# Split weights written once to a DRAM scratch and loaded from there by the later sequences

**Trace summary.** The page is one execution under the profiler, slowest core; times in us unless marked ns, Lnnn a source line. Parts: engine busy times, 40 slices in busy tenths (PEclk is TensorE's granted clock), DMA queues, the critical chain, the costliest instruction groups (busy, mean ns, idle before and its releaser), DMA issues.

```text
span 1818.5 us, 25190 instructions
## 1 busy us (share of the span) xinstructions
PE 1647.5 (91%) x8264; PEld 1370.2 (75%) x8264; DVE 1282.7 (71%) x2544; ACT 986.5 (54%) x1761; POOL 492.9 (27%) x209
## 2 busy tenths in 40 slices
PE   1839899999988989999897989999998999999998
PEld 0737788888666878888775778888866788888887
DVE  6776877767883887776885687776798467666441
ACT  3525556655824556664762555665582555654370
POOL 0022212213352222123342231222434212221342
PEclk9999999999999999999998999999999999999999
DMA  5011111112223111012223111111222211111221
GB/s 215 1 54 65 50 36 59 59 58 82 82 82 112 36 58 57 26 59 92 71 92 123 47 47 36 58 59 59 82 82 93 81 36 52 54 59 47 81 83 68
DMA packets 30804, 122.33 MB, mean 67 GB/s; under 512 B 3409, under 2 KB 3537, under 8 KB 28625
## 3 DMA queue, kind: packets, MB, share of 16 engines
q1 hardware_dynamic: 30672, 120.67, 19.4%
HBM read 116.46 MB, written 4.19 MB: 66 GB/s over the span
## 4 chain that ended last, share of the span: by engine, by line
PE 40%; issue 32%; DVE 12%; POOL 12%; ACT 3%; DVEq 1%; DMA 0%; POOLq 0%; ACTq 0%; SPq 0%
PE bank L921 12%; PE bank L923 12%; PE bank L922 12%; POOL w L362 11%; PE bank L1006 4%; DVE tb L592 2%; DVE prob L765 1%; DVEq L760 1%; DVE act L789 1%; DVE adj L678 1%; ACT prob L481 1%; DVE cand L653 1%; DVE rowmax L756 0%; PE bank L1032 0%; ACT adj L394 0%
## 5 line engine op out<-in xcount | busy, mean ns | idle before, releaser
L362 POOL TENSOR_TENSOR w<-wraw,w 128x1024 fp32r<-128x1024 f32 x192 | 467.8, 2441 | 1194.8 <-ACT w L424 1194.7
L921 PE MATMUL bank<-xT,w 128*128 128x512 f32 (+1 forms) x832 | 316.8, 381 | 11.7 <-DVE xT L717 10.5
L923 PE MATMUL bank<-xT,w 128*128 128x512 f32 (+1 forms) x832 | 310.4, 373 | 0.0
L922 PE MATMUL bank<-xT,w 128*128 128x512 f32 (+1 forms) x832 | 310.3, 373 | 0.0
L481 ACT ACTIVATE prob<-bank,nbias 128x512 f32<-128x512 f32 x256 | 176.6, 690 | 212.8 <-DVE nbias L762 212.8
L424 ACT CAST w<-wraw 128x1024 fp32r<-128x1024 f32 x192 | 199.4, 1046 | 86.3 <-PE bank L923 59.4
L921 PE MATMUL bank<-act,w 128*128 128x512 f32 (+1 forms) x576 | 219.3, 381 | 0.9 <-DVE act L727 0.8
L923 PE MATMUL bank<-act,w 128*128 128x512 f32 (+1 forms) x576 | 212.3, 369 | 0.0
L922 PE MATMUL bank<-act,w 128*128 128x512 f32 (+1 forms) x576 | 212.2, 368 | 0.0
L773 DVE TENSOR_TENSOR probT<-bank,probT 128x512 fp32r<-128x512 f32 x256 | 160.3, 685 | 56.1 <-ACT probT L491 55.7
L921 PEld LDWEIGHTS bank<-xT,w 128*128 128x128 f32 x832 | 156.5, 188 | 39.4 <-DVE xT L717 9.2
(11 more groups left out here) (114 smaller groups left out, 3032.9 us busy)
## 6 DMA issues: line engine op xcount, KB each, us to landing
wraw<-weights_in SPq DMA_DIRECT2D x192, 512.0 KB, 3.2
adaw<-ada_w_in SPq DMA_DIRECT2D x4, 1536.0 KB, 14.5
adj<-x_in SPq DMA_DIRECT2D x4, 1024.0 KB, 6.4
xr<-x_in SPq DMA_DIRECT2D x4, 1024.0 KB, 4.8
out<-x SPq DMA_DIRECT2D x4, 1024.0 KB, 4.5
tb<-cond_in SPq DMA_DIRECT2D x4, 256.0 KB, 7.2
small<-cols_in SPq DMA_DIRECT2D x1, 64.0 KB, 1.8
```

Of the source, the lines that this page charges most:

```text
L362: nc.gpsimd.tensor_tensor(w[:, region, 1, span], wraw[:, n % 2, :], w[:, region, 0, span].bitcast(F32), ALU.subtract)\
L921: pe.matmul(dst, w_hi_ap, x_hi_ap, start=first, stop=False)
L922: pe.matmul(dst, w_hi_ap, x_lo_ap, start=False, stop=False)
L923: return pe.matmul(dst, w_lo_ap, x_hi_ap, start=False, stop=last)
```

**Timings so far.**

| what | value |
|---|---|
| time, median of 3 | 1821.23 us (1819.34 to 1821.27) |
| the profiled execution | 1818.5 us, span first to last instruction |
| mean granted TensorE clock | 0.987 |
| TensorE busy | 1647.5 us, 91% |
| VectorE busy | 1282.7 us, 71% |
| ScalarE busy | 986.5 us, 54%, of it weight rounding 199.4 us (192 of 1046 ns) |
| GpSimd busy | 492.9 us, 27%, of it the rests 467.8 us (192 of 2441 ns) |
| DMA moved | 122.33 MB, mean 67 GB/s |
| weight half, 512 KB | lands 3.2 us after its issue (median) |
| modulation weights, 1536 KB each, four in a row | land in 14.5 us (median) |

**Computes.**

```python
adj = (s * cond) * softmax(x) / sqrt(512)          # per sequence, 512x512; diagonal set to -inf
x = x + mask_of_the_5120_largest(adj)
shift1, scale1, gate1, shift2, scale2, gate2 = split(cond @ ada_w + ada_b)
x1 = ln(x) * (1 + scale1) + shift1
q, k, v = split(x1 @ qkv_w + qkv_b)                # 16 heads of 128
a = softmax(q k^T * 128 ** -0.5) v
y = x + gate1 * (a @ out_w + out_b)
h = gelu((ln(y) * (1 + scale2) + shift2) @ ffn_w1 + ffn_b1)
x = x + (y + gate2 * (h @ ffn_w2 + ffn_b2))
```

**Patch.** The loop now covers the two middle sequences, and the first is written out ahead of it. In the first sequence the weights are loaded and split as before, and SyncE writes each split half (rounded value and rest, 1 MB) from its place in `w` to a scratch in DRAM; ScalarE waits for that write before it reuses the place. In the other three sequences ScalarE and GpSimd split nothing: SyncE waits until TensorE has freed the place and loads 1 MB from the scratch straight into it, and TensorE waits for that load's semaphore.

```diff
--- before.py
+++ after.py
@@ -132,6 +132,24 @@
 
 
 PLACE = places()
+PLACES = [(region, half) for region in range(2) for half in range(2)]
+
+
+def turns():
+
+    turn, uses = {}, dict.fromkeys(PLACES, 0)
+    for n in range(NHALF):
+        turn[n] = uses[PLACE[n]]
+        uses[PLACE[n]] += 1
+    return turn, uses
+
+
+TURN, USES = turns()
+
+
+def is_first(b):
+
+    return isinstance(b, int) and b == 0
 
 
 def block_kernel(nc, x, cond, weights, ada_w, cols, out):
@@ -219,6 +237,8 @@
         def col(name, i):
             return small[:, COLS[name][0] + i:COLS[name][0] + i + 1]
 
+        scratch = nc.dram_tensor("split_weights", (NHALF, P, 2, HALF), F32, kind="Internal").ap()
+
         bank = [ctx.enter_context(nc.psum_tensor(f"bank{i}", [P, 512], F32)) for i in range(8)]
 
         def total(step):
@@ -234,6 +254,8 @@
         raw_in = [sem("raw_in0"), sem("raw_in1")]
         ident_zero, consts_ready = sem("ident_zero"), sem("consts_ready")
         w_hi, w_ready = sem("w_hi"), sem("w_ready")
+        w_saved = {place: sem(f"w_saved{place[0]}{place[1]}") for place in PLACES}
+        w_in = {place: sem(f"w_in{place[0]}{place[1]}") for place in PLACES}
         ada_done = sem("ada_done")
         q_done, k_done, v_done, pv_done = sem("q_done"), sem("k_done"), sem("v_done"), sem("pv_done")
         q_hi, k_hi, v_hi, o_hi = sem("q_hi"), sem("k_hi"), sem("v_hi"), sem("o_hi")
@@ -258,7 +280,6 @@
         waits_met = sem("waits_met")
 
 
-        W_CREDIT = 2
         STORE_CREDIT = 16
         Y2_CREDIT = C
 
@@ -276,22 +297,65 @@
             eng.wait_ge(signal, value)
             eng.sem_inc(waits_met, 1)
 
+        def w_place(n):
+
+            region, half = PLACE[n]
+            return w[:, region, :, half * HALF:(half + 1) * HALF].bitcast(F32)
+
         def w_wait(eng, b, n):
 
-            eng.wait_ge(w_ready, b * NHALF + (n + 1 + W_CREDIT))
+            if is_first(b):
+                eng.wait_ge(w_ready, n + 1)
+            else:
+                eng.wait_ge(w_in[PLACE[n]], b * (16 * USES[PLACE[n]]) + 16 * (TURN[n] + 1))
 
 
         @block.sync
         def _(sp):
-            pairs = weights.rearrange("(m s) p n -> m s p n", s=2)
-
-            def load_halves(b, lo, hi):
-                with sp.Fori(lo // 2, hi // 2) as m:
-                    for slot in range(2):
-
-                        wait_apart(sp, w_ready, b * NHALF + m * 2 + (slot + W_CREDIT - 1))
-                        src = pairs[bass.ds(m, 1), slot].rearrange("a p n -> (a p) n")
-                        sp.dma_start(wraw[:, slot, :], src).then_inc(raw_in[slot], 16)
+            def save_split(n):
+
+                sp.wait_ge(w_ready, n + 1)
+                sp.dma_start(scratch[n], w_place(n)).then_inc(w_saved[PLACE[n]], 16)
+
+            def load_raw(lo, hi):
+                for n in range(lo, hi):
+                    if n >= 2:
+                        sp.wait_ge(w_ready, n - 1)
+                    sp.dma_start(wraw[:, n % 2, :], weights[n]).then_inc(raw_in[n % 2], 16)
+                    if n >= 2:
+                        save_split(n - 2)
+
+            def load_split(b, n, freed, count):
+
+                wait_apart(sp, freed, count)
+                sp.dma_start(w_place(n), scratch[n]).then_inc(w_in[PLACE[n]], 16)
+
+            def load_v(b, q):
+                for j in range(2):
+                    if q:
+                        load_split(b, v_half(q, j), v_done, b * H + QUAD * q)
+                    else:
+                        load_split(b, v_half(q, j), y2_done, b * C + (Y2_CREDIT - 1))
+
+            def load_qk(b, h):
+                if h >= 2:
+                    load_split(b, qk_half(h), k_done, b * H + (h - 1))
+                else:
+                    load_split(b, qk_half(h), y2_done, b * C + Y2_CREDIT)
+
+            def load_unit(b, u):
+                for half in range(2):
+                    n = unit_half(u, half)
+                    if u == 0:
+                        load_split(b, n, v_done, b * H + H)
+                    elif u == 1:
+                        load_split(b, n, k_done, b * H + (H - 1 + half))
+                    elif u < 6:
+                        load_split(b, n, y_done, b * Y_PIECES + (u - 1 if u < 5 else Y_PIECES))
+                    elif u < 10:
+                        load_split(b, n, f_done, b * KC + 4 * (u - 5))
+                    else:
+                        load_split(b, n, y2_done, b * C + (Y2_CREDIT + u - 9))
 
             def load_x(b):
                 sp.dma_start(rank, seq(x_seq, b)).then_inc(xn_in, 16)
@@ -306,27 +370,51 @@
                 sp.dma_start(seq(out_seq, b), x2[:, :, :].rearrange("p i d -> p (i d)"))\
                     .then_inc(out_stored, 16)
 
-            def sequence(b, first=False, last=False):
-                load_halves(b, 0, 4)
-                if not first:
-                    store(b - 1)
+            def first_sequence():
+                load_raw(0, 4)
+                wait_apart(sp, xm_ready, 1)
+                load_x(1)
+                load_raw(4, NQKV + 6)
+                wait_apart(sp, pt_done, H * NT)
+                load_x_again(1)
+                load_raw(NQKV + 6, NHALF)
+                save_split(NHALF - 2)
+                save_split(NHALF - 1)
+                for place in PLACES:
+                    sp.wait_ge(w_saved[place], 16 * USES[place])
+
+            def sequence(b, last=False):
+                load_v(b, 0)
+                load_qk(b, 0)
+                load_qk(b, 1)
+                store(b - 1)
                 if not last:
                     wait_apart(sp, xm_ready, b + 1)
                     load_x(b + 1)
-                load_halves(b, 4, NQKV + 6)
+                for h in range(2, H):
+                    if h % QUAD == 2 and h < 14:
+                        load_v(b, h // QUAD + 1)
+                    if h == 14:
+                        load_unit(b, 0)
+                    load_qk(b, h)
+                load_unit(b, 1)
+                load_unit(b, 2)
                 if not last:
 
                     wait_apart(sp, pt_done, b * (H * NT) + H * NT)
                     load_x_again(b + 1)
-                load_halves(b, NQKV + 6, NHALF)
+                for u in range(3, NUNIT):
+                    load_unit(b, u)
 
             sp.sem_inc(out_stored, STORE_CREDIT)
+            for place in PLACES:
+                sp.sem_inc(w_in[place], 16 * USES[place])
             sp.dma_start(small[:, :], cols).then_inc(small_in, 16)
             load_x(0)
             for c in range(C):
                 sp.dma_start(adaw[:, c, :], ada_w[c * P:(c + 1) * P, :]).then_inc(ada_in, 16)
             load_x_again(0)
-            sequence(0, first=True)
+            first_sequence()
             with sp.Fori(1, B - 1) as b:
                 sequence(b)
             sequence(B - 1, last=True)
@@ -345,8 +433,6 @@
                                     base=0, pattern=[[-1, P]], channel_multiplier=1).then_inc(consts_ready, 1)
             nc.gpsimd.affine_select(out=before[:, :], in_=ones[:, :], compare_op=ALU.is_gt, fill=0.0,
                                     base=0, pattern=[[1, P]], channel_multiplier=-1).then_inc(consts_ready, 1)
-            pool.sem_inc(w_ready, W_CREDIT)
-
             def clear_diagonal(t):
 
                 wait_apart(pool, adj_ready, t + 1)
@@ -354,11 +440,11 @@
                                         fill=minus_inf, base=0, pattern=[[-1, NT], [1, T]],
                                         channel_multiplier=-NT).then_inc(diag_done, 1)
 
-            def split_lo(b, n):
+            def split_lo(n):
 
                 region, half = PLACE[n]
                 span = slice(half * HALF, (half + 1) * HALF)
-                pool.wait_ge(w_hi, b * NHALF + (n + 1))
+                pool.wait_ge(w_hi, n + 1)
                 nc.gpsimd.tensor_tensor(w[:, region, 1, span], wraw[:, n % 2, :],
                                         w[:, region, 0, span].bitcast(F32), ALU.subtract)\
                     .then_inc(w_ready, 1)
@@ -370,19 +456,20 @@
                 pool.wait_ge(ties_counted, t + 1)
                 nc.gpsimd.tensor_tensor(x_rows, x_rows, gtm[:, :], ALU.add).then_inc(x_gt_ready, 1)
 
-            def sequence(b, last=False):
+            def first_sequence():
                 for n in range(NHALF):
-                    if n == unit_half(NUNIT - 1, 0) and not last:
-                        add_greater(b + 1)
-                    if n == qk_half(5) and not last:
-                        clear_diagonal(b + 1)
-                    split_lo(b, n)
+                    if n == unit_half(NUNIT - 1, 0):
+                        add_greater(1)
+                    if n == qk_half(5):
+                        clear_diagonal(1)
+                    split_lo(n)
 
             clear_diagonal(0)
             add_greater(0)
-            with pool.Fori(0, B - 1) as b:
-                sequence(b)
-            sequence(B - 1, last=True)
+            first_sequence()
```

(18 more changed lines are left out.)

**Effect.** The edit saved 3.0% of the run time.

The changed kernel takes 1765.68 us (1764.62 to 1767.44, 4 runs), the kernel before beside it 1820.28 us (1817.26 to 1821.27): ratio 0.970, 95% interval 0.969 to 0.972.

What follows compares the result with a forecast made beforehand. TensorE, busy for 91% of the span, was taken to bound the kernel. 1821 - 15 - 8 - 3 - 5 + 4 = 1794 us, stated as 1797 since part of the 15 might return as another wait; range 1783 to 1811.

Steps and rivals of the forecast that it cites:

- The cause: VectorE under GpSimd splits: an instruction that starts under a split ends only when that split does; GpSimd matters through VectorE.
- The ends of the second and third sequence: TensorE's wait for yT behind the scalings to z was to go with GpSimd quiet: 15 us.
- The MLP, forecast at 8 us: TensorE's waits for the bisection counts were to give about 4 us in each of two sequences, 8 us.
- its 5 us: Shorter gaps around the two norms, and the reduced clock behind them, put at 5 us.
- One loop turn fewer: At the loop's turn, where TensorE waits 3.4 us, one turn fewer was to give 3.4 us.
- ScalarE's share off the path: The splits taken from ScalarE were said to lie off the path; no gain was put on them.
- The charge for the 1 MB loads, 4 us: Unit 2 of the output projection, with some 4 us free: 1 us and a little queueing in three sequences, 4 us.
- The queueing that would have made the change slower: 1 MB transfers queue like the modulation weights, units lack a few us each: about 1850 us; chance of slower 0.07.

**Why the prediction had the right cause and half the size.**

The forecast was 1797 us (1783 to 1811) against 1821 us before; 1765.7 us were measured beside 1820.3 us.

The main cause of the 54.6 us is that GpSimd no longer computes rests in three of four sequences: its instruction of 2.4 us held the VectorE instructions that started under it and read two operands in SBUF, or one in a plain tensor_scalar of 512 columns (65 of 65 counted cases), and VectorE was what TensorE waited for. Two runs show it from both sides. With only GpSimd's subtraction cut to 16 columns, and the old rounding and the old loads kept, the kernel took 1763.1 us instead of 1815.5 (both with the first sequence written out ahead of the loop). With weights loaded from the scratch, and idle copies and subtractions of nearly the real length (2.32 us) put back, the changed kernel took 1824.3 us beside 1822.2 us for the kernel before.

Point by point:

- **The cause was right.** The forecast put the gain on VectorE instructions that are held until a GpSimd split ends. It said this of every instruction that starts under a split, which is too wide: those that read PSUM were held in 0 of 213 cases.
- **The ends of the second and third sequence, forecast at 15 us: right.** Matmul for matmul they gave 8.0 and 8.1 us. The scalings to z fell from 6.02 to 1.92 us, the wait behind them from 7.51 to 1.20 us.
- **The MLP, forecast at 8 us: half its size.** It gave 7.2 us in each of two sequences, 14.4 us. The term was read off TensorE's wait for the counts, 4.2 us a sequence, but the held instructions slow the whole chain on VectorE: the rest of a hidden tile took 2.75 us instead of 0.69 in five of its 16 places, and these rests were held for 11.0 us a sequence in all. A wait listed at one line was not all of the loss in its stage.
- **The heads: the step that failed.** The sum had no term for them: its 5 us stood for the gaps around the norms and the clock behind those. Yet TensorE's waits of the second sequence before the change had 7.2 us for the softmax, of which 0.3 us were left. The heads gave 6.4 us at one place of each middle sequence, 3.9 us at the start of the fourth, and 2.3 us in the first head of the second and of the third. At that one place TensorE had waited 4.81 us for the softmax, after two splits had held the sort keys for 4.1 us, and the clock fell to 1.2 GHz behind it, which cost the 16 transposes 1.6 us more. The forecast took neither the hold nor the clock there into account.
- **One loop turn fewer, forecast at 3.4 us: half of it came.** The end of the first sequence gave 5.8 us, 5.0 of it at the turn, where the wait of 3.39 us and the reduced clock behind it fell away. But at the end of the second sequence the remaining turn cost 5.97 us instead of 3.51, 3.1 us with the clock behind it. That leaves 1.9 us. The layout alone, with all splits and the old loads kept, took 1815.5 instead of 1820.3 us.
- **ScalarE's share off the path: nearly.** With the rests cut, cutting the rounding too gave 4.6 us (1763.1 to 1758.5 us). With full rests it gave 15.4 us, of which about 11 us depend on the splits being there: half of the 15.4 us came in the two middle MLPs, where each split then started earlier and held the rests of the hidden tiles for 5.8 instead of 10.8 us a sequence. The way of the other half stays open.
- **The charge for the 1 MB loads, 4 us: right at its place, too low in all.** TensorE waited 3.1 us in all for loads of the scratch, three times, each at the third unit of the output projection. But the changed kernel is 7.2 us slower than the one with both splits cut and 512 KB loads (1758.5 us): 3.8 us in the output projections and norms, and 3.2 us at the longer turn of the loop. A turn took 3.1 to 3.5 us in the kernels with 512 KB loads and 6.0 to 6.1 us in the three with 1 MB loads; why was not tested. The queueing that would have made the change slower did not come: a 1 MB load landed in 5.4 us (median).
- **Clock.** Missing clock, as one minus the mean granted clock times the span, fell from 23.6 to 12.3 us. It belongs to the stages above and is part of their sums. Short of the last few us, the granted clock is reduced in ten stretches before and in five after, each of them at a TensorE wait of 1.3 to 7.6 us, so a wait taken away gave more than its length. The forecast allowed for it only within its 5 us.

**What to carry to other kernels.**

An engine with slack can still set the time through another: list the VectorE instructions that last longer than their usual time under a GpSimd instruction, over all stages, and add up what each chain behind them costs, not only the waits that one line shows. Taking such work off GpSimd can be worth more than the list of TensorE's waits says, as removed waits brought back clock besides. And read that list to its end: here the row that the forecast left out, 7.2 us for the softmax, stood second in it. When a work item is suspected of harm by its mere presence, put an idle one of equal length back; here 1.90 us instead of 2.40 us returned only 42 of 55 us.

**What the runs showed of the hardware.**

- Whether VectorE is held goes by its operands: 177 of 177 subtractions with one operand in PSUM ran freely under a GpSimd tensor_tensor, 43 of 43 bisection steps and hidden-layer rests with both in SBUF did not, even at 128x1. A tensor_scalar of 128x1 was not held (0 of 26), those of 128x512 always (13 of 13 for prob).
- GpSimd's subtraction of 1024 float32 columns took 1.90 us in place with one tensor as both inputs, and 2.40 us with two tensors and an fp32r output.
- One turn of the loop cost TensorE 3.1 to 3.5 us in the kernels with 512 KB loads and 6.0 to 6.1 us in those with 1 MB loads, nearly always without a cause that the profile shows. In the traces before and after the change a stretch at 1.2 GHz followed each turn (mean granted clock 0.70 and 0.66 in the 4 to 5 us behind it).
